# Feature-pair tower on one core: couples transposed later in pairs, a longer gather lead, fewer column slots

## The edit

The column slots go from 24 to 20, and the couples that a tile transposes for the next one from 8 to 6. In the first tile these are now at steps 112, 116 and 120 (before: 108, 112, 116 and 120), and the field sums are transposed at step 108 (before: 104). In a later tile the eight pairs of couples, which were at steps 4, 16, 32, 48, 64, 80, 96 and 112, are at 8, 20, 36, 56, 72, 84, 100 and 116. The MLP of the tile before moves from steps 8, 16, 24, 32 to 4, 12, 20, 28, the first copies for the inner units from step 6 to 2, and the field sums from step 56 to 76. The gathers may start 48 products ahead of their transposition and not 32; the gather slots stay at 8.

```diff
-XT_SLOTS = 24
+XT_SLOTS = 20
...
-AHEAD = XT_SLOTS - COUPLES
-MLP_STEPS = (8, 16, 24, 32)
+AHEAD = 6
+PAIR_STEPS = [8, 20, 36, 56, 72, 84, 100, 116]
+MLP_STEPS = (4, 12, 20, 28)
...
-    work[N_STEPS - GROUP * (AHEAD // 2 + 1)].append(("fields", 0, 0))
     for j in range(0, AHEAD, 2):
         work[N_STEPS - GROUP * (AHEAD - j) // 2].append(("couples", 1, j))
+    work[N_STEPS - GROUP * (AHEAD // 2 + 1)].append(("fields", 0, 0))
     return work
...
     work = {d: [] for d in range(N_STEPS)}
-    for j in range(0, COUPLES, 2):
-        n = COUPLES * t + AHEAD + j
+    for j, d in enumerate(PAIR_STEPS):
+        n = COUPLES * t + AHEAD + 2 * j
         if n < COUPLES * TILES:
-            work[j * N_STEPS // COUPLES // GROUP * GROUP + GROUP].append(("couples", *divmod(n, COUPLES)))
+            work[d].append(("couples", *divmod(n, COUPLES)))
+        if AHEAD + 2 * j == COUPLES - 2:
+            work[d + GROUP].append(("fields", t, 0))
     for d, what in zip(MLP_STEPS, (("mlp1", t - 1, 0), ("mlp1", t - 1, 1), ("mlp2", t - 1, 0), ("mlp3", t - 1, 0))):
         work[d].append(what)
-    work[6].append(("extra", t, 0))
+    work[2].append(("extra", t, 0))
     for s in range(1, SETS):
         work[step_at("inner", s - 1, 2) + 10].append(("extra", t, s))
-    work[56].append(("fields", t, 0))
     return work
...
-GATHER_LEAD = 32
+GATHER_LEAD = 48
```

## The program it belongs to

```python
e = jnp.stack([tbl_0[ids[:, 0]], ..., tbl_31[ids[:, 31]]], axis=1)      # 2048 x 32 x 64
II, JJ = np.triu_indices(32, k=1)                                       # 496 pairs
z = jnp.sum(e, axis=-1)
outer = jnp.einsum('bpd,pde,bpe->bp', e[:, II, :], kernels, e[:, JJ, :])
h = jnp.concatenate([z, outer, dense_ctx], axis=1)                      # 2048 x 544
h = jnp.maximum(h @ W_top1 + b_top1, 0.0)                               # 512
h = jnp.maximum(h @ W_top2 + b_top2, 0.0)                               # 256
y = h @ W_top3                                                          # 1
```

## Baseline

| what | value |
|---|---|
| time, median of 3 runs | 1104.59 us (1103.06 to 1107.46) |
| the profiled execution: its time, its span | 1112.12 us, 1110.3 us |
| TensorE matmul busy | 878.8 us (79%), 4480 matmuls |
| VectorE busy | 616.8 us (56%) |
| GpSimd busy (mostly 512 gathers) | 485.0 us (44%), mean 946 ns of a gather |
| ScalarE busy | 136.2 us (12%) |
| mean granted TensorE clock | 0.919 |

### One profiled run, no edit

The page is one execution under the profiler, slowest core; times in us unless marked ns, Lnnn a source line. Parts: engine busy times, 40 slices in busy tenths (PEclk is TensorE's granted clock), DMA queues, the critical chain, the costliest instruction groups (busy, mean ns, idle before and its releaser), DMA issues.

```text
span 1110.3 us, 11120 instructions
## 1 busy us (share of the span) xinstructions
PE 878.8 (79%) x4480; PEld 306.9 (28%) x4480; DVE 616.8 (56%) x568; ACT 136.2 (12%) x185; POOL 485.0 (44%) x518
## 2 busy tenths in 40 slices
PE   0213256999925759999988899989987999999998
PEld 0101012333301213333333233333322333333333
DVE  0110135788613445658777755577765745888860
ACT  0001000102002002212020022020200112201001
POOL 6777635001675544446555643455555534000000
PEclk9965568999966869999999999999999999999999
DMA  9211101000111100001111100011111100000000
GB/s 339 80 26 27 22 10 20 1 1 5 22 27 23 21 17 15 18 16 22 23 21 20 23 17 13 16 21 23 20 20 22 20 15 15 4 1 1 1 1 0
DMA packets 24122, 28.02 MB, mean 25 GB/s; under 512 B 13188, under 2 KB 13316, under 8 KB 23944
## 3 DMA queue, kind: packets, MB, share of 16 engines
q0 software_dynamic: 16384, 16.81, 8.3%
q1 hardware_dynamic: 7680, 10.49, 2.7%
q10 hardware_dynamic: 8, 0.01, 0.0%
HBM read 27.27 MB, written 0.01 MB: 25 GB/s over the span
## 4 chain that ended last, share of the span: by engine, by line
PE 70%; another core or an unknown queue 18%; DVE 5%; ACT 2%; issue 2%; POOL 2%; DMA 0%; DVEq 0%; ACTq 0%
PE y L551 38%; PE acc L567 20%; PE y L597 5%; DVE prod L501 4%; PE y L613 3%; PE y L536 3%; POOL rows L308 2%; ACT xt L353 2%; PE y L602 1%; PE y L623 1%; DVE z_rows L474 0%; DMA ids_sb<-ids 0%; DMA rows<-tbl,ids_sb 0%; PE y L579 0%
## 5 line engine op out<-in xcount | busy, mean ns | idle before, releaser
L501 DVE TENSOR_TENSOR prod<-y,xt 128x1024 f32<-128x1024 f32 x496 | 577.5, 1218 | 427.2 <-PE y L551 228.1
L308 POOL DMA_INDIRECT rows<-tbl,ids_sb x512 | 484.3, 946 | 461.2 <-DVE prod L501 274.3
L551 PE MATMUL y<-xt,kw 64*128 64x512 f32 x1984 | 507.6, 641 | 176.0 <-issue 81.6
L551 PEld LDWEIGHTS y<-xt,kw 64*128 64x128 f32 x1984 | 184.3, 194 | 469.9 <-issue 408.1
L567 PE MATMUL acc<-prod,ones_strip 128*32 128x512 f32 x1984 | 249.2, 622 | 0.3 <-DVE prod L501 0.3
L353 ACT COPY xt<-y 128x1024 f32<-128x1024 f32 (+1 forms) x40 | 33.7, 842 | 619.9 <-PE y L536 250.2
L567 PEld LDWEIGHTS acc<-prod,ones_strip 128*32 128x32 f32 x1984 | 53.0, 112 | 182.5 <-issue 120.4
L536 PE MATMUL y<-ident,rows 128*128 128x128 f32 x256 | 39.4, 295 | 49.6 <-DMA rows<-tbl,ids_sb 37.5
L474 DVE TENSOR_REDUCE z_rows<-rows 128x8 f32<-128x512 f32 x64 | 41.3, 676 | 32.3 <-DMA rows<-tbl,ids_sb 32.3
L597 PE MATMUL y<-h_in,w_sb 128*128 128x512 f32 x128 | 56.8, 596 | 0.7 <-ACT h_in L384 0.7
L536 PEld LDWEIGHTS y<-ident,rows 128*128 128x128 f32 x256 | 29.0, 148 | 83.2 <-issue 61.9
(11 more groups left out here) (21 smaller groups left out, 42.6 us busy)
## 6 DMA issues: line engine op xcount, KB each, us to landing
rows<-tbl,ids_sb POOLq DMA_INDIRECT x512
kw<-pair_k SPq DMA_DIRECT2D x14, 512.0 KB, 6.1
w_sb<-w SPq DMA_DIRECT2D x1, 1024.0 KB
w_sb<-w SPq DMA_DIRECT2D x1, 512.0 KB
kw<-pair_k SPq DMA_DIRECT2D x1, 384.0 KB
ids_sb<-ids SPq DMA_DIRECT2D x1, 256.0 KB, 2.9
kw<-pair_k SPq DMA_DIRECT2D x1, 256.0 KB, 3.8
w1z_sb<-w1z SPq DMA_DIRECT2D x1, 256.0 KB
```

What stands on the lines that cost most here:

```text
L308: pool.indirect_dma_start(out=rows[:, s, c, h, :], out_offset=None, in_=tables[f], in_offset=bass.IndirectOffsetOnAxis(ap=ids_sb[:, b, f:f ...
L501: nc.vector.tensor_tensor(prod[:, n % PROD_SLOTS, :, 0:w], y_banks[u % Y_SLOTS][:, :, 0:w], x, ALU.mult).then_inc(y_read, 1)
L551: last = nc.tensor.matmul(y[:, h, 0:w], kw[part, d, :], xt[part, slot_of(t, units[h][0] // 2), 0:w], start=True, stop=True)
```

## Expected

The prediction took TensorE to set the time from the second tile on; 24 us off the first tile's end and 0 in the later tiles gave 1104.6 - 24 = 1081 us, range 1058 to 1104.

## Timing with the edit

The kernel now needs 1.6% more time.

| | before | after |
|---|---|---|
| time, median of 10 runs each | 1109.5 us (1102.9 to 1115.3) | 1126.3 us (1122.1 to 1134.1) |
| ratio after / before, 95% interval | | 1.0164 (1.0128 to 1.0200) |
| the profiled execution: its time, its span | 1112.1 us, 1110.3 us | 1118.6 us, 1116.8 us |

The profiled execution of the kernel after happens to be quicker than all ten timed ones, so its trace shows only 6.5 us of the loss. The ratios of the experiments are to runs of the kernel before in the same series, and for the spread gathers, the even pairs and the lead of 32 only to its quicker runs (8 of 19, 1091.0 to 1106.2 us; the median of all 19 is 1109.2 us), so these four ratios stand 0.7 to 1.1% higher than the medians would give.

A forecast was written before the change was run, and what follows sets the result against it.

The forecast's parts named there:

- The later tiles were put at 0: In the later tiles the same transposes, copies and MLP only change places: 0 us.
- 24 of the 52 idle us at the end of the first tile were to go: From 300 to 420 us TensorE is idle for 52 us; two thirds of 36 us, 24 us, were to go.
- The step behind it: First-tile end: gathers start 12 steps or 16 us earlier; 48 instead of 64 due by its end, 20 us less.
- that wait for the slot: First-tile end: the ninth couple's gathers must wait for the slot step 112 frees; one reason for counting only two thirds.
- From the second tile on TensorE sets the time: From 444 to 555 us TensorE is busy for 107.7 of 111 us, so it sets the time.
- The way to end slower that was named: Bunch only moves forward; two 12-step gaps add short bunches in every later tile: about 1113 us; chance of slower 0.12.

## Looking back

### Why the prediction was wrong

**The main cause.** The change made the kernel 1.6% slower (1126.3 against 1109.5 us) because in a later tile two of its pairs of couples, and not one, stand only 12 steps behind the pair before, and the gathers of such a pair are laid over those of the pair before. GpSimd then issues 10 to 12 gathers in a row, one per 1.25 us, and while it does, finished work of TensorE becomes known to the other engines late: in the second tile a product started 6.0 us after its bank was full, TensorE waited for that product, and its next step ran at half rate (2.08 us for 1.13). With all instructions of the changed kernel at their places, and only these gathers waiting up to 4 products longer, so that the pairs' gathers lie evenly, the time was 1103.8 us, 0.9908 of the kernel before (1113.4 us in that series); the changed kernel was at 1.0164. With the pairs themselves moved to even steps it was 1095.6 us, where the kernel before took 1109.2 us. So the places of the pairs, the 20 slots and the MLP steps don't make the loss; the overlap of the gathers does. The longer lead has a part of its own, at the end of the first tile, where it keeps the hoped-for gain small (below).

**The later tiles were put at 0**, since the same transposes, copies and MLP would only change places. This step failed, and it decides the sign. In the two traces the second, third and fourth tile take 11.5, 2.6 and 4.9 us longer, 19 us in place of 0. Of the last tile, where no dense run of gathers remains, the trace explains a part: it has one more pair of couples to transpose, and the first layer of the MLP, moved to step 4, now waits 2.4 us for the copy of the last sums.

**24 of the 52 idle us at the end of the first tile were to go.** The place was right, the size wrong: the second tile began 12.6 us earlier in the trace (407.4 for 420.0 us), and 3 of these had come before step 28, where nothing had changed. The step behind it was that a bunch gets shorter by being started earlier and by having fewer gathers due, nearly one to one. The earlier start bought nothing: the first bunch was 33 gathers in a row in place of 32, 22 us earlier, and its late products add up to 34.2 us in place of 33.6. With the lead put back to 32 the changed kernel was not slower but faster (1109.0 for 1126.3 us; the kernel before took 1109.2 in that series). Its first bunch cost the same 34.2 us, but in the next one it issued 11 gathers in a row and not 23, because with a lead of 48 the ninth and tenth couple's 16 gathers are all due before step 112 frees their slots; the late products there add up to 12.5 us and not 26. The prediction named that wait for the slot, and took it only as something that lessens the gain. Behind the first bunch the change did better than the kernel before: 26 us of late products in place of 37. What counts is how densely the gathers are issued. Started at step 52 and thinned to one per product, they let the changed kernel through its first tile in 313.9 us and not 368.4; the same, from step 44 on, in the kernel before gave 313.6 for 380.7 us. (These two runs move the start as well as the pace; that an earlier start alone doesn't do it, the change itself shows.) The whole kernels took 1077.3 and 1061.2 us, so with the gathers spread the change still costs 1.5%.

**From the second tile on TensorE sets the time.** Right, and that is why late news from TensorE counts there: it waits for the products that wait for it.

**The way to end slower that was named** (the bunch only moves forward, and a second 12-step gap adds short bunches in every later tile) is what happened. It got too small a chance, and 1113 us, for which no sum was given, was too low: the bunches cost more than the waits that could be seen at one place before. The trace before had shown their price: late products of 2.4 and 2.3 us at steps 112 and 113 of the second tile, and of 6.8 us at step 112 of the third, each in or just behind a run of 8 gathers.

**What stays open.** The single traces hold 11 us between the changed kernel and the one with even gathers, 1116.8 and 1105.7 us; the medians are 22 us apart, and where the other half is lost wasn't seen, since the profiled execution of the changed kernel was quicker than its timed ones, and that of the kernel with even gathers the slowest of its six. Open too is why the change still costs 1.5% with spread gathers: 4.7 us of the 12.4 between those two traces lie in the second tile, where about as many products are late in both (8 and 9 over 1.5 us). And it isn't known what it is in a dense run of gathers that delays TensorE, nor whether its matmuls themselves or only the news of them are held up.

### What to carry to other kernels

Pace the issue of indirect gathers, and not only their deadline: lay out the starts of all gathers in one list and look for places where two series overlap. A gather engine that is busy for 44% of the time can still stop the engine that bounds the kernel when its work comes in runs; the share of busy time doesn't show it, but the gap before each instruction does (0.30 us, row after row). When an engine waits for something unnamed, compare the time at which the work ended with the time at which its semaphore rose, and look at what ran at full rate meanwhile.

### What the runs showed of the hardware

With up to four gathers issued in 10 us no product in eight traces was over 1.5 us late, with eight 97 of 134 were; the worst was 30.3 us. The delay ends 4 to 6 us after a long run: in five traces with 30 to 33 gathers in a row, the last product that was held up started 3.9 to 5.9 us after the last of these gathers had ended. In the trace after, the run ends at 313.7 us, and four late raises of TensorE's semaphores come together from 319.55 to 319.73 us. The Trainium skill, "SBUF — State Buffer", section on the two separate sides, names the port that GpSimd and VectorE share as the only place on the engines' side where they contend, and says that TensorE and ScalarE never wait on anyone. No trace here shows a VectorE product slowed in a bunch (1.21 to 1.23 us, within and without), while in the trace after ScalarE's copy at 319.75 us started 4.8 us after the modelled end of the transposes it reads; nothing here points to that port, and what delays TensorE wasn't found.
